# Four transposes of TensorE moved behind the next slot's first projection

## The chip, the cores and the metric

The kernel runs on one core of one Trainium2 chip. The metric is the device time of one execution in microseconds (us), from the chip's own timing. A core has five engines that run side by side, each with its own list of instructions: TensorE (PE in the profile, with PEld for its weight loads), VectorE (DVE), ScalarE (ACT), GpSimd (POOL) and SyncE (SP), which here issues the transfers from memory. They are held in step by semaphores alone: an instruction that waits holds up everything behind it on its engine.

## The reference

One decoder layer on x of 2 x 256 tokens by 512. It has three parts, each followed by an addition and a layer norm: a state space block (Mamba-2 style), a cross attention to 2 x 512 context rows, and a mixture of three experts. The change is in the first, which in short is:

```
h = x * rsqrt(mean(x*x) + eps) * norm_w
gate, hBC, dt = split(h @ in_proj_w.T)          # 8192, 8192 + 2*1024, 128
hBC = silu(causal_conv(hBC, conv_w, conv_b))    # 4 taps
hid, B, C = split(hBC)                          # 128 heads of 64, 8 groups of 128
dt = softplus(dt + dt_bias)
M = (C B^T) * L      per head, within chunks of 128 tokens; L from the running sum of -exp(A_log) * dt
y = M @ (hid * dt) + (what the chunk before hands on) + Dp * hid
y = group_rmsnorm(y * silu(gate)) * gnorm_w     # 8 groups of 1024 channels
out = x + y @ out_proj_w.T
```

All of it is float32; matrix products of that precision are made as three products of split operands (high times high, low times high, high times low).

## The kernel before

The block works through 8 groups (g) of 1024 channels. A group has 8 tiles (u = 0 to 7) of 128 channels, two heads each, and all 512 tokens lie along the free axis. Time within a group is cut into 9 slots (s = 0 to 8), and the groups overlap: a tile u goes through its steps in the slots u+1 to u+4, so that slot s works on tile s-1 (its convolution, and the turn of it into token order), s-2 (its heads' matrices), s-3 (gating, splitting) and s-4 (output projection) at once. `at.tile(k)` gives the group and the tile that is k slots behind. A slot of TensorE in the middle of a group is, in this order:

- `project(g, 2s)`: 12 matmuls of 128x512 into one bank, the values `hid` of tile s-1 (L889)
- `project(g, 2s+1)`: 12 more, its gate (L889)
- `out_proj` of tile s-4: 12 matmuls (L970)
- `within` of tile s-2: 24 small matmuls (L954, L959), which need `mix_heads`, `to_tokens` and GpSimd's `off_mat` of that tile, and the y of the tile before taken out of its bank
- `transposes` of tile s-1: four turns of `hid` into the bank `tr_ps` (L938), which need `hid` (ScalarE, L448) and the bank emptied by `to_tokens` of the tile before

Each of the other engines has its own order, written out by hand too. VectorE in a slot: `within`'s scaling and addition of tile s-3 (L698), `mix_heads` of tile s-2 (L690), the convolution of tile s-1 (three steps, L659), two weight splits `split_lo` (L649), `low_wo` of tile s-3 (L704), `to_tokens` of tile s-1 (`hc` L676, `hcd` L681), which waits for the transposes, and the odd rows' differences for a later tile (L712). GpSimd: `gated_y` of tile s-3 (L359), behind VectorE's L698; `off_matrix` of tile s-2 (L352); `low_y` (L364) and `add_sq` (`sq_sum`, L371) of tile s-3, the last behind ScalarE's square. ScalarE: first tap of the convolution (L434), a weight split (L426), `y_hi` of tile s-3 (L474), behind `gated_y`; `wo_hi` (L467), the gate's activation (L459), another weight split, the activation of `hid` (L448), the square (L479), and absolute values (L485). In the slots 4 and 0 it also makes four exponentials of 128x1024 (L492), with a table load ahead of them and one behind them. SyncE refills weights and rows behind semaphores of these engines.

The first slots of group 0 are written out by hand; from slot 4 on a loop runs over the groups 0 to 6, and the last group is written out again. The slots below are numbered from 0, so the sixth slot is s = 5, and the tile that it turns is u = 4.

Of the kernel before, what the change touches and what calls it, by code (L numbers as in the profile page):

```python
# [44 lines left out]
class Slot:  # L45
# [4 lines left out]
    def tile(self, k):  # L50
# [3 lines left out]
        u += SLOTS  # L54
        return (self.before, u) if self.before is not None and u < U else None
WR = 3
TERMS = ((0, 0), (1, 0), (2, 0), (0, 1), (1, 1), (0, 2))
Q_RUNS = ((0, 3), (3, 2), (5, 1))
ROWS = len(TERMS) * AD
MROWS = 3 * REP  # L60
# [11 lines left out]
class EarlyInputs:  # L72

    def __init__(self, nc, ctx):
# [17 lines left out]
        self.k_st = [ctx.enter_context(nc.sbuf_tensor(f"k_st{i}", [P, CT], BF16)) for i in range(RING)]  # L92
        self.k_parts_d = nc.dram_tensor("k_parts_d", [len(TERMS), AD, KVH, CT], BF16).ap()
        self.ones_set = ctx.enter_context(nc.semaphore("ones_set"))
# [17 lines left out]
def ssm_block(nc, A, x_acc, early):  # L112
# [4 lines left out]
    with ExitStack() as ctx:  # L117
        def sb(name, shape, dt=F32):
            return ctx.enter_context(nc.sbuf_tensor(name, shape, dt))

        def sem(name):
            return ctx.enter_context(nc.semaphore(name))
# [25 lines left out]

        w_raw = sb("w_raw", [P, WR, 2, KD, P])
        w_hi = sb("w_hi", [P, WR, KD, P], F32R)  # L150
        w_lo = sb("w_lo", [P, WR, KD, P], F32R)
        wo_raw = sb("wo_raw", [P, 2, 2, D])
# [52 lines left out]
        h_split = sem("h_split"); h_low = sem("h_low"); s_const = sem("s_const"); s_chan = sem("s_chan"); s_x = [sem(f"s_x{t}") for t in range(TT)]; s_wdt = sem("s_wdt")  # L205
        w_loaded = [sem(f"w_loaded{i}") for i in range(WR)]
        w_hi_done = sem("w_hi_done"); w_lo_done = sem("w_lo_done")
# [26 lines left out]
        def _(sp):  # L234
# [7 lines left out]
            def load_w(g, j):  # L242
                sp.dma_start(w_raw[:, j % WR], A["w_main"][bass.ds(g * PAIRS + j, 1)].rearrange(
                    "a p j k o -> (a p) j k o")).then_inc(w_loaded[j % WR], 16)

# [84 lines left out]
            for part, done in enumerate((early.k_part1, early.k_part2, early.k_part3)):  # L330
                sp.wait_ge(done, NB)
                for i, (_, kj) in enumerate(TERMS):
                    if kj == part:
# [538 lines left out]
        def _(pe):  # L872
# [13 lines left out]
            def products(ps, n):  # L886
                for k in range(KD):
                    for i, (w, h) in enumerate(((w_hi, h_hi), (w_hi, h_lo), (w_lo, h_hi))):
                        ins = nc.tensor.matmul(ps[:], w[:, n % WR, k, :], h[:, k, :], start=k == 0 and i == 0,  # L889
                                               stop=k == KD - 1 and i == 2)  # L890
                ins.then_inc(proj_ready, 1)

            def project(g, n):
                pe.wait_ge(w_lo_done, HV * g + n + 1)
                if n == 0:
                    pe.wait_ge(conv_done, (U + 2) * g + 1)
                elif n == 1:
                    pe.wait_ge(gate_done, U * g + 1)
                elif n == 3:
                    pe.wait_ge(conv_done, (U + 2) * g + 2 + 1)  # L900
                elif n % 2:
                    pe.wait_ge(gate_done, U * g + (n - 3) // 2 + 1)
                else:
                    u = (n - 2) // 2
                    pe.wait_ge(conv_done, (U + 2) * g + (u + 2 if u else 1) + 1)
                products(proj_ps[n % 2], n)
# [10 lines left out]
            def off_products(g, first=False):  # L917
                if not first:
                    pe.wait_ge(hcd_done, U * g + 1)
                for b in range(NB):  # L920
                    early_s, late_t = slice(b * EB, b * EB + P), slice(b * EB + P, (b + 1) * EB)
                    ins = nc.tensor.matmul(tr_ps[:, (NB + b) * P:(NB + b + 1) * P], bT[:, early_s], cT[:, late_t],
                                           start=True, stop=True)
                ins.then_inc(cb_ready, 1)

            def transposes(g, u, before):
                if u:
                    pe.wait_ge(hcd_done, U * g + u)
                elif before is not None:
                    pe.wait_ge(hcd_done, U * before + U)  # L930
                if u == 1 or before is None:
                    pe.wait_ge(cb_done, 2 * g + 2)
                    if before is not None:
                        pe.wait_ge(ms_done, before + 1 + 1)
                pe.wait_ge(hid_ready, (U + 2) * g + 3 + u + 1)
                for c in range(TT):
                    cols = slice(c * P, (c + 1) * P)
                    ins = nc.tensor.transpose(tr_ps[:, cols], hid[:, u % 2, cols], ident[:])  # L938
                ins.then_inc(tr_ready, 1)

            def within(g, u):
                if u == 0:
                    pe.wait_ge(cb_done, 2 * g + 1)
                else:
                    pe.wait_ge(within_done, U * g + u)
                pe.wait_ge(hc_done, U * g + u + 1)
                pe.wait_ge(m_done, U * g + u + 1)
                pe.wait_ge(off_mat_done, U * g + u + 1)
                pe.wait_ge(hcd_done, U * g + u + 1)
                for c in range(TT):  # L950
                    cols = slice(c * P, (c + 1) * P)
                    for hh in range(2):
                        rows = slice(hh * HD, (hh + 1) * HD)
                        nc.tensor.matmul(y_ps[rows, cols], hc[:, u % 2, c, rows], m_mat[:, 2 * u + hh, cols],  # L954
                                         start=True, stop=c % 2 == 0)
                    if c % 2:
                        for hh in range(2):
                            rows = slice(hh * HD, (hh + 1) * HD)
                            ins = nc.tensor.matmul(y_ps[rows, cols], hcd[:, u % 2, c // 2, rows],  # L959
                                                   off_mat[:, u % 2, hh, c // 2, :], start=False, stop=True)  # L960
                ins.then_inc(y_ready, 1)

            def out_proj(g, u):
                pe.wait_ge(wo_lo_done, U * g + u + 1)
                pe.wait_ge(y_lo_done, U * g + u + 1 + 1)
                for t in range(TT):
                    if u == 0:
                        pe.wait_ge(out_added, TT * g + t + 1)
                    for i, (y, w) in enumerate(((y_hi, wo_hi), (y_hi, wo_lo), (y_lo, wo_hi))):
                        ins = nc.tensor.matmul(out_ps[t][:], y[:, u % 2, t * P:(t + 1) * P], w[:, u % 2, :],  # L970
                                               start=u == 0 and i == 0, stop=u == U - 1 and i == 2)
                    if u == U - 1:
                        ins.then_inc(out_ready, 1)
                if u < U - 1:
                    ins.then_inc(out_step, 1)

            def sums(g, more):
                pe.wait_ge(hcd_done, U * g + U + (1 if more else 0))
                pe.wait_ge(sq_done, U * g + U + 1)
                for t in range(TT):  # L980
                    ins = nc.tensor.matmul(tr_ps[:, t:t + 1], sq_sum[:, t * P:(t + 1) * P], ones[:, 0:1],
                                           start=True, stop=True)
                if not more:
                    ins.then_inc(ss_ready, 1)

            def slot(at):
                s, g = at.s, at.g
                if at.new:
                    project(g, 2 * s)
                if s == 2 and at.before is not None:  # L990
                    sums(at.before, at.new)
                if at.new and s == 2:
                    off_products(g)
                if at.new:
                    project(g, 2 * s + 1)
                if s == 3 and at.before is not None:
                    out_proj(at.before, U - 1)
                elif s != 2 and at.tile(4):
                    out_proj(*at.tile(4))
                if at.tile(2):  # L1000
                    within(*at.tile(2))
                if at.new and s == 1:
                    pair_products(g, at.before)
                if at.tile(1):
                    transposes(*at.tile(1), at.before)

            pe.wait_ge(h_low, KD)
# [72 lines left out]
def attention_ffn_block(nc, A, x_acc, early):  # L1080
# [4 lines left out]
    with ExitStack() as ctx:  # L1085
# [107 lines left out]
        def _(sp):  # L1193
            sp.wait_ge(early.ones_set, RING)
            sp.wait_ge(early.k_out, 16 * len(TERMS))
            load_keys(sp, early, 0)
# [679 lines left out]
```

## Time and profile before

| | |
|---|---|
| median of 3 runs | 1037.15 us (1036.95 to 1037.44) |
| profiled execution, its own time | 1037.66 us |
| span of its profile, first to last instruction | 1035.9 us |
| mean granted TensorE clock | 0.981 of full speed |
| TensorE, VectorE, ScalarE, GpSimd busy | 94%, 80%, 60%, 47% of the span |
| a group of the state space block | some 92 us; eight of them end at about 785 us |

The span is 1.8 us shorter than the execution's own time, and that execution 0.5 us longer than the median. Times in the timelines count from the start of the span. A row of a timeline gives the start, the duration, the engine, the line in the kernel, the operation, output and inputs, and the count; in brackets stands the idle time of the engine just before, and who ended it. Matmuls overlap in their pipeline: what counts is the distance of their starts, not the duration of one.

### The profile page before, as it was taken

How to read it: one execution, taken by the hardware profiler on the slowest of the kernel's cores; microseconds unless marked ns; L12 is line 12 of the kernel's file. 1: busy time of each engine (PE TensorE's matmuls, PEld its weight loads, DVE VectorE, ACT ScalarE, POOL GpSimd, SP SyncE). 2: the span in 40 equal slices, each digit the busy share in tenths (PEclk: the TensorE clock that was granted, in tenths of full speed). 3: DMA queues.
4: the chain of work that ended last, by engine and by line, in shares of the span. 5: the costliest groups of instructions: out<-in, count | busy, mean ns of one | idle time of the engine just before them, and what ended most of it. 6: DMA issues, size and time to landing. Idle time of an engine off the chain costs nothing. (4 is left out here: it accounts for less than half of the span.)

```text
span 1035.9 us, 19058 instructions
## 1 busy us (share of the span) xinstructions
PE 971.9 (94%) x5858; PEld 724.6 (70%) x5858; DVE 829.4 (80%) x1341; ACT 620.1 (60%) x1067; POOL 486.8 (47%) x365
## 2 busy tenths in 40 slices
PE   5589999999999999999999999999999799998997
PEld 4467877878787878778787877888876133336876
DVE  6998979989897997989799888989755777746454
ACT  4587677585757757575866667576632256672320
POOL 1045635644563655465456545545663025563321
PEclk9899999999999999999999999999999689999999
DMA  5555444434443444435344434445202434420001
GB/s 185 175 182 171 148 129 138 155 128 135 147 167 124 139 160 134 141 122 174 113 150 151 162 115 149 142 142 225 72 11 88 102 108 128 128 83 0 2 1 41
DMA packets 44369, 128.52 MB, mean 124 GB/s; under 512 B 6864, under 2 KB 9520, under 8 KB 43184
## 3 DMA queue, kind: packets, MB, share of 16 engines
q1 hardware_dynamic: 44336, 128.11, 37.7%
q8 instruction: 18, 0.29, 0.1%
q14 instruction: 15, 0.12, 0.0%
HBM read 123.40 MB, written 4.59 MB: 124 GB/s over the span
## 5 line engine op out<-in xcount | busy, mean ns | idle before, releaser
L359 POOL TENSOR_TENSOR y_tmp<-y_tmp,gate 128x512 f32<-128x512 f32 x64 | 130.3, 2036 | 222.4 <-DVE y_tmp L698 222.4
L889 PE MATMUL proj_ps<-h_hi,w_hi 128*128 128x512 f32 x568 | 229.9, 405 | 0.6 <-DVE w_lo L649 0.6
L659 DVE SCALAR_TENSOR_TENSOR conv_acc<-proj_ps,conv_w,conv_acc 128x510 f32<-128x510 f32 (+2 forms) x237 | 176.6, 745 | 61.5 <-ACT conv_acc L434 38.0
L889 PE MATMUL proj_ps<-h_hi,w_lo 128*128 128x512 f32 x568 | 222.3, 391 | 0.0
L889 PE MATMUL proj_ps<-h_lo,w_hi 128*128 128x512 f32 x568 | 222.0, 391 | 0.0
L434 ACT ACTIVATE conv_acc<-proj_ps,conv_b,conv_w 128x512 f32<-128x512 f32 x79 | 61.4, 777 | 161.7 <-PE proj_ps L889 161.3
L649 DVE TENSOR_TENSOR w_lo<-w_raw,w_hi 128x512 fp32r<-128x512 f32 x144 | 136.4, 969 | 13.0 <-ACT w_hi L426 13.0
L889 PEld LDWEIGHTS proj_ps<-h_hi,w_lo 128*128 128x128 f32 x568 | 106.9, 188 | 24.0
L889 PEld LDWEIGHTS proj_ps<-h_hi,w_hi 128*128 128x128 f32 x568 | 107.0, 188 | 22.9 <-issue 1.2
L889 PEld LDWEIGHTS proj_ps<-h_lo,w_hi 128*128 128x128 f32 x568 | 107.3, 189 | 20.2
L352 POOL TENSOR_TENSOR off_mat<-off_mat,cb_off 128x512 f32<-128x512 f32 x64 | 82.8, 1294 | 60.6 <-DVE cb_off L725 60.6
L371 POOL TENSOR_TENSOR sq_sum<-sq_sum,sq 128x512 f32<-128x512 f32 x56 | 79.1, 1412 | 64.3 <-ACT sq L479 64.3
L1417 DVE TENSOR_REDUCE nmax<-max_ps 128x1 f32<-128x512 f32 x128 | 82.5, 686 | 24.1 <-PE max_ps L1588 22.9
L970 PE MATMUL out_ps<-wo_hi,y_hi 128*128 128x512 f32 x256 | 99.9, 390 | 0.0
L970 PE MATMUL out_ps<-wo_lo,y_hi 128*128 128x512 f32 x256 | 99.6, 389 | 0.0
L970 PE MATMUL out_ps<-wo_hi,y_lo 128*128 128x512 f32 x256 | 99.6, 389 | 0.0
L364 POOL TENSOR_TENSOR y_lo<-y_tmp,y_hi 128x512 fp32r<-128x512 f32 x64 | 86.6, 1353 | 22.5 <-ACT y_hi L474 22.5
L1363 ACT ACTIVATE probs<-sc_ps 128x1024 f32<-128x1024 f32 x64 | 65.5, 1025 | 42.0 <-PE sc_ps L1609 40.9
L704 DVE SCALAR_TENSOR_TENSOR wo_lo<-wo_raw,gnorm,wo_hi 128x512 fp32r<-128x512 f32 x64 | 86.4, 1350 | 5.1 <-ACT wo_hi L467 5.1
L426 ACT CAST w_hi<-w_raw 128x512 fp32r<-128x512 f32 x144 | 87.3, 608 | 0.0
L954 PE MATMUL y_ps<-m_mat,hc 128*64 128x128 f32 x1024 | 81.0, 279 | 4.8 <-DVE hcd L681 2.8
L485 ACT ACTIVATE m_mat<-m_mat,acs_tok 128x128 f32<-128x128 f32 x256 | 80.1, 389 | 1.9 <-DMA m_mat<-acs_rows 1.9
(278 smaller groups left out, 1730.9 us busy)
## 6 DMA issues: line engine op xcount, KB each, us to landing
w_raw<-in_w_main SPq DMA_DIRECT2D x72, 512.0 KB, 3.3
m_mat<-acs_rows SPq DMA_DIRECT2D x64, 512.0 KB, 5.1
wo_raw<-in_w_out SPq DMA_DIRECT2D x32, 512.0 KB, 3.3
off_mat<-exp_acs SPq DMA_DIRECT2D x64, 256.0 KB, 4.2
w<-in_w SPq DMA_DIRECT2D x6, 1024.0 KB, 5.3
early_space<-in_ctxT SPq DMA_DIRECT2D x1, 2048.0 KB, 8.8
k_parts_d<-k_parts SPq DMA_DIRECT2D x6, 256.0 KB, 2.9
k_st<-k_parts_d SPq DMA_DIRECT2D x8, 192.0 KB, 4.6
```

Of the source, the lines that this page charges most:

```text
L352: nc.gpsimd.tensor_tensor(off_mat[:, u % 2], off_mat[:, u % 2], cb_off[:].unsqueeze(1).to_broadcast([P, 2, NB, P]), ALU.mult).then_inc(off ...
L359: nc.gpsimd.tensor_tensor(y_tmp[:, u % 2, :], y_tmp[:, u % 2, :], gate[:, u % 2, :], ALU.mult).then_inc(gated, 1)
L364: nc.gpsimd.tensor_tensor(y_lo[:, u % 2, :], y_tmp[:, u % 2, :], y_hi[:, u % 2, :].bitcast(F32), ALU.subtract).then_inc(y_lo_done, 1)
L426: nc.scalar.copy(w_hi[:, n % WR].rearrange("p k o -> p (k o)"), w_raw[:, j % WR, n % 2].rearrange("p k o -> p (k o)")).then_inc(w_hi_done, 1)
L485: ins = nc.scalar.activation(m_mat[:, 2 * u, cols], m_mat[:, 2 * u, cols], ACT.Abs, scale=-1.0, bias=acs_tok[:, c, bass.ds(g * HG + 2 * u, ...
L649: nc.vector.tensor_tensor(w_lo[:, n % WR].rearrange("p k o -> p (k o)"), w_raw[:, n // 2 % WR, n % 2].rearrange("p k o -> p (k o)"), w_hi[ ...
L659: ins = nc.vector.scalar_tensor_tensor(acc[:, :, k:], src[:, :, :SEQ - k], conv_w[:, col, KC - 1 - k], acc[:, :, k:], ALU.mult, ALU.add)
L704: nc.vector.scalar_tensor_tensor(wo_lo[:, u % 2, :], wo_raw[:, u // 2 % 2, u % 2, :], gnorm[:, bass.ds(g * U + u, 1)], wo_hi[:, u % 2, :]. ...
L889: ins = nc.tensor.matmul(ps[:], w[:, n % WR, k, :], h[:, k, :], start=k == 0 and i == 0, stop=k == KD - 1 and i == 2)
L954: nc.tensor.matmul(y_ps[rows, cols], hc[:, u % 2, c, rows], m_mat[:, 2 * u + hh, cols], start=True, stop=c % 2 == 0)
L970: ins = nc.tensor.matmul(out_ps[t][:], y[:, u % 2, t * P:(t + 1) * P], w[:, u % 2, :], start=u == 0 and i == 0, stop=u == U - 1 and i == 2)
L1417: nc.vector.tensor_reduce(nmax[:, s, t, 2 * m + i:2 * m + i + 1], max_ps[:, i, :], AX.X, ALU.max, negate=True).then_inc(smax_done, 1)
```

## The change

In every group the transposes of tile u = 4 are left out at the end of slot 5 and issued in slot 6, between its first projection (n = 12) and its second (n = 13). The function is the same, with the same waits; its arguments come from `at.tile(2)`, which in slot 6 is that tile. Every other engine's order stays as it was.

```diff
 WR = 3
+LATE_TURN = 5
...
                 if at.new:
                     project(g, 2 * s)
+                if s == LATE_TURN + 1:
+                    transposes(*at.tile(2), at.before)
                 if s == 2 and at.before is not None:
                     sums(at.before, at.new)
...
                 if at.new and s == 1:
                     pair_products(g, at.before)
-                if at.tile(1):
+                if at.tile(1) and s != LATE_TURN:
                     transposes(*at.tile(1), at.before)
```

## Rows read from the trace of the kernel before

**Rows 1.** The page's first part: busy time, share of the span, instructions.

```profile
PE 971.9 (94%) x5858; PEld 724.6 (70%) x5858; DVE 829.4 (80%) x1341; ACT 620.1 (60%) x1067; POOL 486.8 (47%) x365
```

**Rows 2.** Waits of TensorE, 81 to 731 us: total, times, longest.

```profile
PE tr_ps L938 <- ACT hid L448: 13.9, 21, 0.9
```

**Rows 3.** Timeline of TensorE in group 3, slots 5 and 6.

```profile
363.17 0.39 PE L959 MATMUL y_ps<-off_mat,hcd 128*64 128x128 f32 x4
364.41 0.66 PE L938 MATMUL tr_ps<-ident,hid 128*128 128x128 f32 x4 [0.85 <-ACT hid L448]
364.82 0.48 PE L889 MATMUL proj_ps<-h_hi,w_hi 128*128 128x512 f32 x1
...
373.19 0.66 PE L954 MATMUL y_ps<-m_mat,hc 128*64 128x128 f32 x8
...
374.65 0.66 PE L938 MATMUL tr_ps<-ident,hid 128*128 128x128 f32 x4
```

**Rows 4.** Timeline of TensorE in slot 1 of the next group.

```profile
415.70 0.66 PE L938 MATMUL tr_ps<-ident,hid 128*128 128x128 f32 x4 [0.88 <-ACT hid L448]
```

**Rows 5.** Timeline of VectorE in group 3, slots 3 to 6.

```profile
347.75 1.21 DVE L690 TENSOR_TENSOR m_mat<-m_mat,cb 128x1024 f32<-128x1024 f32 x1
...
351.31 0.68 DVE L649 TENSOR_TENSOR w_lo<-w_raw,w_hi 128x512 fp32r<-128x512 f32 x1
...
353.61 1.77 DVE L704 SCALAR_TENSOR_TENSOR wo_lo<-wo_raw,gnorm,wo_hi 128x512 fp32r<-128x512 f32 x1
355.31 0.68 DVE L676 TENSOR_TENSOR hc<-tr_ps,dt_tok 128x512 f32<-128x512 f32 x1
...
359.48 2.52 DVE L659 SCALAR_TENSOR_TENSOR conv_acc<-proj_ps,conv_w,conv_acc 128x510 f32<-128x510 f32 x3 [0.58 <-ACT conv_acc L434]
...
365.21 0.69 DVE L676 TENSOR_TENSOR hc<-tr_ps,dt_tok 128x512 f32<-128x512 f32 x1
...
367.62 1.21 DVE L690 TENSOR_TENSOR m_mat<-m_mat,cb 128x1024 f32<-128x1024 f32 x1
...
375.45 0.69 DVE L676 TENSOR_TENSOR hc<-tr_ps,dt_tok 128x512 f32<-128x512 f32 x1
```

**Rows 6.** Timeline of ScalarE in group 3, slots 5 and 6.

```profile
363.73 0.63 ACT L448 ACTIVATE hid<-conv_acc 128x512 f32<-128x512 f32 x1
...
372.24 0.63 ACT L448 ACTIVATE hid<-conv_acc 128x512 f32<-128x512 f32 x1
```

**Rows 7.** Timeline of TensorE from slot 0 to 1, where no transposes stand between.

```profile
405.12 0.39 PE L959 MATMUL y_ps<-off_mat,hcd 128*64 128x128 f32 x4
405.43 0.50 PE L889 MATMUL proj_ps<-h_hi,w_hi 128*128 128x512 f32 x1
...
408.33 0.39 PE L889 MATMUL proj_ps<-h_hi,w_hi 128*128 128x512 f32 x1
```

**Rows 8.** Timeline of GpSimd in group 3, slots 3 and 6.

```profile
351.33 1.81 POOL L364 TENSOR_TENSOR y_lo<-y_tmp,y_hi 128x512 fp32r<-128x512 f32 x1
353.51 1.33 POOL L371 TENSOR_TENSOR sq_sum<-sq_sum,sq 128x512 f32<-128x512 f32 x1 [0.37 <-ACT sq L479]
...
369.96 1.29 POOL L352 TENSOR_TENSOR off_mat<-off_mat,cb_off 128x512 f32<-128x512 f32 x1
...
373.47 1.32 POOL L371 TENSOR_TENSOR sq_sum<-sq_sum,sq 128x512 f32<-128x512 f32 x1 [0.97 <-ACT sq L479]
```

**Rows 9.** Timeline of VectorE in group 3, slot 7.

```profile
385.71 0.69 DVE L676 TENSOR_TENSOR hc<-tr_ps,dt_tok 128x512 f32<-128x512 f32 x1 [0.17 <-PE tr_ps L938]
```

**Rows 10.** Timeline of VectorE in the last group, slots 3 and 6.

```profile
722.33 1.80 DVE L704 SCALAR_TENSOR_TENSOR wo_lo<-wo_raw,gnorm,wo_hi 128x512 fp32r<-128x512 f32 x1
...
743.76 0.69 DVE L676 TENSOR_TENSOR hc<-tr_ps,dt_tok 128x512 f32<-128x512 f32 x1 [1.95 <-PE tr_ps L938]
```

**Rows 11.** Timeline of GpSimd in the last group, slot 3.

```profile
722.30 1.28 POOL L371 TENSOR_TENSOR sq_sum<-sq_sum,sq 128x512 f32<-128x512 f32 x1 [0.45 <-ACT sq L479]
```

**Rows 12.** Timeline of ScalarE in slot 0 of the next group.

```profile
400.85 0.62 ACT L474 CAST y_hi<-y_tmp 128x512 fp32r<-128x512 f32 x1 [0.68 <-POOL y_tmp L359]
```

## The prediction, made before the changed kernel ran

> **What bounds the kernel now.** I read the page's busy times first: TensorE is busy 94% of the span, VectorE 80% [rows 1]. Matmuls are pipelined, so that says only that TensorE is nearly always occupied; what moves the end is where it stands still. The table of waits, over the stretch in which the groups repeat, has one line for TensorE: its transposes (L938) wait for ScalarE's activation of `hid` (L448), 21 times, 13.9 us in all, 0.9 at most [rows 2]. That is three waits in each group, and group 3 (all stretches below are of it unless I say otherwise) shows two of them: 0.85 us ahead of the transposes at 364.41, which is the tile u=4 of the sixth slot, and 0.88 ahead of those at 415.70, the tile u=0 of the next group [rows 3, 4]. The change works on the first. Then I read the timelines of the four engines through that stretch, to see who is next in line.
>
> **What is moved.** Four transposes and their waits go from the end of slot 5 to behind the first projection of slot 6, in all 8 groups. No instruction, byte or DMA is added or taken away, and TensorE issues no DMA. SyncE's loads are asked for behind `y_ready` and the weight splits, which move by 2 us at most, and are used a slot (10.26, below) or more later. Nothing in the new place is waited for anew: the projection n=12 needs the convolution of u=4, which VectorE begins at 359.48 and ends 2.52 later, at 362.00 [rows 5], ahead of TensorE; the `hid` that the transposes need is there at 363.73 + 0.63 = 364.36 [rows 6], and they now come later than that. So the 0.85 us go from this place for certain.
>
> **TensorE's new times.** The last matmuls of `within` start at 363.17 [rows 3]. A projection right behind `within` starts 0.31 after such a row (405.12 to 405.43), and what stands behind its 12 matmuls starts 2.90 after its first (408.33) [rows 7]. So the projection n=12 runs from 363.48, the transposes of u=4 start at 366.38, not 364.41: 1.97 later. Projection n=13 follows 0.41 behind them (364.41 to 364.82) at 366.79. Two projections and the output projection behind them took 8.37 to the start of `within` (364.82 to 373.19); one projection and the output projection are two thirds of that, 5.58 [rows 3]. So TensorE is ready for `within` u=4 at 372.37 and, 1.46 later (373.19 to 374.65), for the transposes of u=5 at 373.83. Before, they started at 374.65. If nothing else held them, a group would gain 0.82.
>
> **What is late next: VectorE.** It takes its work in a written order, and its step behind the transposes, `to_tokens` (`hc`, L676), started at 365.21, 0.80 after them [rows 3, 5], with no idle time before it. Now it starts at 366.38 + 0.80 = 367.18, and VectorE stands still for 1.97. Queued behind it are the odd rows' differences, `within`'s scaling (which starts GpSimd's `gated_y`), `mix_heads`, the convolution of u=5, two weight splits and `low_wo`. `mix_heads` starts 2.41 after `hc` (365.21 to 367.62): now 369.59. I call that time m and count from it, since the chain behind it has no slack that could take up the delay: in slot 6 GpSimd finishes `off_mat` at m + 3.63 (369.96 + 1.29 − 367.62) [rows 5, 8], and ScalarE, which has `gated_y` to wait for and four more steps in its order, ends `hid` of u=5 at m + 5.25 (372.24 + 0.63 − 367.62) [rows 5, 6]. With m = 369.59 these are 373.22 and 374.84. So `within` u=4 waits for `off_mat` from 372.37 to about 373.3, and the transposes of u=5 wait for `hid` until 374.89 (0.05 from the one to the other, as 364.36 to 364.41). Before: 374.65. The whole 0.82 is given back one slot later, and 0.24 more. I take that as settled to ±0.2 per group, since every term is a row.
>
> **Whether the delay of VectorE lives on.** In slots 6 to 8 VectorE was already as full as TensorE: `hc` of u=6 waits only 0.17 for TensorE, 10.26 after the `hc` of u=5 [rows 5, 9]. How fast a late VectorE catches up hangs on what it shares with GpSimd. Row: with `split_lo` (L649) starting at 351.31 and GpSimd's `y_lo` at 351.33, the first took its plain 0.68 and the second 1.81; with `sq_sum` at 353.51 and `low_wo` (L704) at 353.61, GpSimd took 1.33 and VectorE 1.77 [rows 5, 8]. Whichever starts first runs, the other stands still until it is done. The Trainium skill (SBUF — State Buffer, section SBUF: two separate sides) states it as an exclusive lock that the first takes for its whole instruction, with the other fully blocked; by that rule a lead of hundredths decides, and these rows agree. The forecast and the first rival differ by nothing but who starts first.
>
> Slot 3 is a slot in which VectorE is late already (`hc` without a wait), and so the pattern for slots 6 to 8 after the change: from `mix_heads` (347.75) to `low_wo` 5.86, to the next `hc` (355.31) 7.56 [rows 5]. In slots 6 to 8 `sq_sum` starts 5.85 after `mix_heads` (367.62 to 373.47) [rows 5, 8]. So GpSimd would lead `low_wo` by about 0.01. The nearest rows: GpSimd led by 0.03 in the last group (722.30 against 722.33) and went first, `low_wo` took 1.80 [rows 10, 11]; VectorE led by 0.02 (above) and went first. I take GpSimd first, by the sign and by the row for this same pair; the other is likely enough to be a case.
>
> With GpSimd first a slot of late VectorE takes 2.41 + 7.56 to 7.62, about 10.0, against 10.26: the delay shrinks by some 0.26 in a slot. `hc` u=5 comes at 369.59 + 7.59 = 377.18 (+1.73), u=6 at +1.47, u=7 at +1.21. TensorE has room for that in slots 7 and 8: `hid` u=6 ends at 377.18 + 2.41 + 5.25 = 384.84, and TensorE comes to its transposes at 374.89 + 10.26 = 385.15. But in slot 0 ScalarE's `y_hi` u=6, which waits 0.68 for GpSimd and so for VectorE, starts at 400.85 [rows 12], and from there ScalarE's timeline shows no idle time, through exponentials and two table loads, up to the `hid` that the transposes at 415.70 wait for [rows 4]. That chain starts 1.2 later, and those transposes about 1.15. TensorE comes to them 0.24 later, so the wait of slot 1 grows from 0.88 to about 1.8, and TensorE, ScalarE and VectorE go on from there together, 1.15 later. Seven groups hand over to another: 7 × 1.15 = 8.0. In the last group VectorE has room (`hc` u=5 waits 1.95 for TensorE [rows 10]), so a part of the 0.82 may stay: −0.3 by estimate from these rows. Sum: +7.7 us. On the profiled execution's 1037.66 (0.5 over the median) that is 1045.4, on the median of 1037.15 it is 1044.8.
>
> **Rivals.**
> *The delay is shed in slot 6 or 7* (VectorE gets `low_wo` in ahead of `sq_sum`). Then `low_wo` takes about the 0.68 of the split that went first [rows 5], `hc` comes at some m + 6.6, a slot is 9.0 long and the 1.97 are gone within two slots. What stays is the 0.24 of slot 6, seven times: +1.7, less the 0.3 of the last group: 1038.5, within 0.2%. For it: the lead is 0.01. Against it: its sign, and the row of 0.03. It can also be so in some groups and not in others: 1039.5 to 1043.
>
> *The wait simply goes* (faster). If what `to_tokens` sets off were not what `hid` u=5 waits for, 0.82 would stay in each of seven groups and some 0.4 in the last: −6.1, 1031.0. It decides at the 7.45 us between the transposes of u=4 and TensorE's arrival at those of u=5 (366.38 to 373.83): the chain between them must be shorter than that to keep all of it, and than 8.27 (to 374.65) to keep any. The rows give 0.80 + 2.41 + 5.25 + 0.05 = 8.51. The Trainium skill (Perfetto Trace Analysis, section Identifying the Most-Contended Engine) says that kernels generally gain by work on the engine with the highest occupancy, which is TensorE here; by that rule the time would be this rival's. The trace agrees on which engine that is, not yet on the gain.
>
> *The delay does not shrink at all*: 7 × 1.9 = +13, 1050. Against it is slot 3's pattern.
>
> **How the numbers follow.** About 0.2% (2 us) is what a measurement of this kernel can tell from no change. Delay carried over in nearly all groups 0.50; in some of them 0.12; shed 0.23; the wait simply goes, wholly or in part, 0.11; no shrinking 0.04. The time is that of the first, 1044.8, with 1043 to 1046.5 as its own range. The range of 8 in 10 reaches from the lower edge of the shed case, 1036.5, to 1047.0. Slower is the first, the second and the last, less what of them stays under 2 us: 0.65. Same is the shed case and that rest: 0.24. Faster 0.11.
>
> **What would show it.** Step 1: no wait at the transposes of u=4, and a wait of VectorE of about 1.9 us for them once in each group. Step 2: new waits of TensorE in slot 6, for `off_mat` at `within` (about 0.8) and for `hid` at the transposes of u=5. Step 3: the wait at u=0 of the next group near 1.8, groups 1.15 longer. Rival one shows 0.9 to 1.1 there, `low_wo` at about 0.7 in slot 6 or 7, and groups 0.2 longer; the faster one shows no new wait in slot 6. I am wrong if GpSimd's lead of 0.01 turns, or if ScalarE's chain in slot 0 starts from something other than `gated_y`.

## The result, and the profile after

The changed kernel takes 1043.69 us (median of 4 runs, 1043.42 to 1044.53), the kernel before in the same comparison 1037.05: a ratio of 1.0067, with a 95% interval of 1.0051 to 1.0083. It is slower by 6.6 us; 7.7 were forecast. The profiled execution took 1043.42, its span is 1041.6. Line numbers behind L56 are one higher than before, and those behind the moved call three; in the kernels of the experiments they shift in the same way by the lines that an edit adds.

The waits of TensorE from 81 to 740 us (total, times, longest), where before there was one line [rows 2]:

```profile
PE tr_ps L939 <- ACT hid L449: 13.3, 14, 1.7
PE y_ps L955 <- POOL off_mat L353: 6.4, 7, 0.9
```

The waits for `hid` went from 21 to 14, since those of the sixth slot are gone; yet their sum hardly fell, and seven waits for GpSimd's `off_mat` came to them. TensorE's timeline in group 3, slots 5 and 6, and the first tile of the next group (to be held against [rows 3, 4]; group 3 starts 2.6 us later than before, by the loss of the groups ahead of it):

```profile
365.76 0.39 PE L960 MATMUL y_ps<-off_mat,hcd 128*64 128x128 f32 x4
366.08 0.50 PE L890 MATMUL proj_ps<-h_hi,w_hi 128*128 128x512 f32 x1
...
368.98 0.60 PE L939 MATMUL tr_ps<-ident,hid 128*128 128x128 f32 x4
369.34 0.48 PE L890 MATMUL proj_ps<-h_hi,w_hi 128*128 128x512 f32 x1
...
375.97 0.66 PE L955 MATMUL y_ps<-m_mat,hc 128*64 128x128 f32 x8 [0.91 <-POOL off_mat L353]
...
377.43 0.65 PE L939 MATMUL tr_ps<-ident,hid 128*128 128x128 f32 x4
...
419.20 0.65 PE L939 MATMUL tr_ps<-ident,hid 128*128 128x128 f32 x4 [1.62 <-ACT hid L449]
```

The projection starts 0.32 behind `within`, and the transposes 2.90 behind that, without a wait. Then `within` of u=4 stands 0.91 for `off_mat`. From the last matmuls of the earlier `within` to the transposes of u=5 it is 377.43 − 365.76 = 11.67 us; before it was 374.65 − 363.17 = 11.48. So slot 6 has given back all that slot 5 saved, and 0.19 more. And at 419.20 the wait ahead of u=0 is 1.62 instead of 0.88.

VectorE in the same stretch (against [rows 5, 9]):

```profile
367.07 0.75 DVE L705 SCALAR_TENSOR_TENSOR wo_lo<-wo_raw,gnorm,wo_hi 128x512 fp32r<-128x512 f32 x1
369.73 0.69 DVE L677 TENSOR_TENSOR hc<-tr_ps,dt_tok 128x512 f32<-128x512 f32 x1 [1.91 <-PE tr_ps L939]
...
372.10 1.22 DVE L691 TENSOR_TENSOR m_mat<-m_mat,cb 128x1024 f32<-128x1024 f32 x1
...
375.67 0.68 DVE L650 TENSOR_TENSOR w_lo<-w_raw,w_hi 128x512 fp32r<-128x512 f32 x1
...
377.96 1.82 DVE L705 SCALAR_TENSOR_TENSOR wo_lo<-wo_raw,gnorm,wo_hi 128x512 fp32r<-128x512 f32 x1
379.71 0.68 DVE L677 TENSOR_TENSOR hc<-tr_ps,dt_tok 128x512 f32<-128x512 f32 x1
...
389.68 0.68 DVE L677 TENSOR_TENSOR hc<-tr_ps,dt_tok 128x512 f32<-128x512 f32 x1
...
399.64 0.68 DVE L677 TENSOR_TENSOR hc<-tr_ps,dt_tok 128x512 f32<-128x512 f32 x1
```

`to_tokens` (`hc`) waits 1.91 for the moved transposes, and after that waits for TensorE no more in this group: VectorE is late, slot after slot 9.97 and 9.96 apart (379.71, 389.68, 399.64), where it followed TensorE at 10.26 before. `low_wo` takes 1.82. GpSimd (against [rows 8]) shows why:

```profile
374.43 1.28 POOL L353 TENSOR_TENSOR off_mat<-off_mat,cb_off 128x512 f32<-128x512 f32 x1
375.67 1.82 POOL L365 TENSOR_TENSOR y_lo<-y_tmp,y_hi 128x512 fp32r<-128x512 f32 x1
377.95 1.29 POOL L372 TENSOR_TENSOR sq_sum<-sq_sum,sq 128x512 f32<-128x512 f32 x1 [0.45 <-ACT sq L480]
```

`sq_sum` starts at 377.95, `low_wo` at 377.96, and `low_wo` takes 1.07 longer than the 0.75 of slot 5, beside the 1.29 of `sq_sum`. That race was lost before the change too; slot 6 then (`sq_sum` in [rows 8]):

```profile
373.57 1.76 DVE L704 SCALAR_TENSOR_TENSOR wo_lo<-wo_raw,gnorm,wo_hi 128x512 fp32r<-128x512 f32 x1
```

`sq_sum` led by 0.10 there, and `low_wo` took 1.76. So the change did not bring the stretched `low_wo`; it made VectorE late, so that the stretch is no longer hidden. Two steps earlier the order is the other way: VectorE's split and GpSimd's `y_lo` share the start of 375.67, and it is `y_lo` that takes 1.82. ScalarE at the end of the chain (against [rows 6, 12]):

```profile
376.72 0.63 ACT L449 ACTIVATE hid<-conv_acc 128x512 f32<-128x512 f32 x1
...
404.49 0.62 ACT L475 CAST y_hi<-y_tmp 128x512 fp32r<-128x512 f32 x1 [1.56 <-POOL y_tmp L360]
...
418.52 0.63 ACT L449 ACTIVATE hid<-conv_acc 128x512 f32<-128x512 f32 x1
```

`y_hi` of slot 0 waits 1.56 for GpSimd instead of 0.68, and the `hid` of the next group's u=0 comes late by it.

### The profile page after: what moved, and what is told of

Read it like the earlier page. It is cut to its first block and busy times, and to the rows that moved or that the text cites. A ratio compares the mean times of both kernels' runs of the same rounds, so it can differ in the third digit from the quotient of the medians.

```text
span 1041.6 us, 19051 instructions
## 1 busy us (share of the span) xinstructions
PE 970.4 (93%) x5858; PEld 723.1 (69%) x5858; DVE 815.5 (78%) x1341; ACT 619.4 (59%) x1067; POOL 500.4 (48%) x365
## 5 line engine op out<-in xcount | busy, mean ns | idle before, releaser
L650 DVE TENSOR_TENSOR w_lo<-w_raw,w_hi 128x512 fp32r<-128x512 f32 x144 | 124.2, 873 | 23.4 <-ACT w_hi L427 23.4
L365 POOL TENSOR_TENSOR y_lo<-y_tmp,y_hi 128x512 fp32r<-128x512 f32 x64 | 101.4, 1584 | 29.3 <-ACT y_hi L475 29.3
L475 ACT CAST y_hi<-y_tmp 128x512 fp32r<-128x512 f32 x64 | 39.8, 621 | 106.7 <-POOL y_tmp L360 106.7
L705 DVE SCALAR_TENSOR_TENSOR wo_lo<-wo_raw,gnorm,wo_hi 128x512 fp32r<-128x512 f32 x64 | 89.5, 1399 | 5.1 <-ACT wo_hi L468 5.1
```

Source lines behind the costliest of these rows:

```text
L365: nc.gpsimd.tensor_tensor(y_lo[:, u % 2, :], y_tmp[:, u % 2, :], y_hi[:, u % 2, :].bitcast(F32), ALU.subtract).then_inc(y_lo_done, 1)
L650: nc.vector.tensor_tensor(w_lo[:, n % WR].rearrange("p k o -> p (k o)"), w_raw[:, n // 2 % WR, n % 2].rearrange("p k o -> p (k o)"), w_hi[ ...
L705: nc.vector.scalar_tensor_tensor(wo_lo[:, u % 2, :], wo_raw[:, u // 2 % 2, u % 2, :], gnorm[:, bass.ds(g * U + u, 1)], wo_hi[:, u % 2, :]. ...
```

## The experiments

Eight more kernels ran, with 4 to 12 executions each; the ratios are to the kernel before, run beside them. A group's length below is the distance of the transposes of u=0 from group 1 to group 7, divided by six: 92.22 us before, 93.12 after. VectorE's delay is how much later `mix_heads` (L690) of u=4 starts than in the kernel before, counted from the transposes of u=3.

**Is it GpSimd's lead over `low_wo` that keeps the delay alive?** ScalarE's square, which starts `sq_sum`, is put behind the absolute values in slots 6 to 8 of the changed kernel.

```diff
+SQUARE_LATE = (6, 7, 8)
...
-                if three:
+                if three and s not in SQUARE_LATE:
                     square(*three)
...
+                if at.tile(3) and s in SQUARE_LATE:
+                    square(*at.tile(3))
```

> The changed kernel, with ScalarE's square moved behind its absolute values in slots 6 to 8, so that GpSimd's sum of squares comes about 1 us later and cannot start ahead of VectorE's low_wo. Theory (the delay of VectorE lives on because GpSimd takes the shared resource 0.01 to 0.04 us ahead of low_wo): low_wo takes about 0.75 instead of 1.8, the delay of 1.9 us is gone by slot 7, the wait at the tile u=0 of the next group falls from 1.6 to 0.9 to 1.1, and the kernel takes 1037.5 to 1039. Rival (VectorE is full and carries the delay whoever goes first): the time stays at 1043 to 1044.5, and the wait at u=0 at 1.6.

Measured: 1038.18 us, ratio to before 1.0010 (1.0002 to 1.0019). VectorE, group 3, slots 5 to 7:

```profile
367.79 0.69 DVE L680 TENSOR_TENSOR hc<-tr_ps,dt_tok 128x512 f32<-128x512 f32 x1 [1.89 <-PE tr_ps L942]
...
376.03 0.74 DVE L708 SCALAR_TENSOR_TENSOR wo_lo<-wo_raw,gnorm,wo_hi 128x512 fp32r<-128x512 f32 x1
376.69 0.68 DVE L680 TENSOR_TENSOR hc<-tr_ps,dt_tok 128x512 f32<-128x512 f32 x1
...
386.53 0.69 DVE L680 TENSOR_TENSOR hc<-tr_ps,dt_tok 128x512 f32<-128x512 f32 x1 [0.21 <-PE tr_ps L942]
```

And TensorE, at the next tile and at u=0 of the next group:

```profile
374.03 0.66 PE L958 MATMUL y_ps<-m_mat,hc 128*64 128x128 f32 x8 [0.92 <-POOL off_mat L354]
...
416.52 0.66 PE L942 MATMUL tr_ps<-ident,hid 128*128 128x128 f32 x4 [0.88 <-ACT hid L450]
```

VectorE is as late as in the changed kernel (1.89), and slot 6 gives back its share as there (0.92). But `low_wo` takes 0.74, the next `hc` comes 8.90 later instead of 9.98, and the one behind it waits for TensorE again. The wait at u=0 is back at 0.88, the group at 92.36. So of the 0.90 that a group lost, 0.76 came through the lost race for `low_wo`, and the other 0.14 is near the 0.19 of slot 6. The rival falls.

The same edit on the kernel before is the control.

> The kernel before, with ScalarE's square behind its absolute values in slots 6 to 8, as in the earlier run on the changed kernel. Theory (in the kernel before VectorE's to_tokens follows TensorE there, and low_wo's 1 us of waiting is hidden): no change, 1036.5 to 1038. Rival (the later square is good for any order of the transposes, so that run showed nothing of the delay): 1030 to 1034.

Measured: 1036.86, ratio 0.9995 (0.9986 to 1.0004). No change: the group is 92.24. VectorE, slot 7:

```profile
383.81 0.74 DVE L707 SCALAR_TENSOR_TENSOR wo_lo<-wo_raw,gnorm,wo_hi 128x512 fp32r<-128x512 f32 x1
385.74 0.69 DVE L679 TENSOR_TENSOR hc<-tr_ps,dt_tok 128x512 f32<-128x512 f32 x1 [1.18 <-PE tr_ps L941]
```

`low_wo` is a microsecond shorter here too, and `hc` waits 1.18 for TensorE instead of 0.17 [rows 9]: where VectorE is not late, the lost race costs nothing.

**Is it VectorE's lateness alone, whatever TensorE does?** In the kernel before, with TensorE untouched, VectorE copies a 128x128 table five times into a buffer that nobody reads, ahead of `to_tokens` in slot 5.

```diff
+                if s == 5:
+                    for i in range(DELAY):          # DELAY = 5
+                        if i:
+                            dve.wait_ge(delay_step, DELAY * g + i)
+                        nc.vector.tensor_scalar(delay[:], ident[:], 1.0, None, ALU.mult).then_inc(delay_step, 1)
+                    dve.wait_ge(delay_step, DELAY * g + DELAY)
                 if one:
                     to_tokens(*one)
```

> The kernel before, with TensorE's order untouched, and five added copies of 128x128 on VectorE in slot 5 just ahead of to_tokens, each waiting for the one before it: extra work of about 2 us, as long as the wait that the change puts there. Theory (what costs is VectorE's delay alone): the group loses as in the changed kernel, 0.9 us each, TensorE's wait at u=0 of the next group is 1.6 to 1.7, and the kernel takes 1042.5 to 1045. Rival (the cost lies in TensorE's new order): at most what the delay itself takes where nothing hides it, 1037 to 1039.

Measured: 1048.26, ratio 1.0101 (1.0085 to 1.0116). That is more than the theory's range, 1042.5 to 1045, and far from the rival's. VectorE, and below it TensorE from slot 5 on:

```profile
370.69 2.37 DVE L778 TENSOR_SCALAR delay<-ident 128x128 f32<-128x128 f32 x5
373.29 0.69 DVE L678 TENSOR_TENSOR hc<-tr_ps,dt_tok 128x512 f32<-128x512 f32 x1 [0.24 <-DVE delay L778]
```

```profile
369.96 0.66 PE L946 MATMUL tr_ps<-ident,hid 128*128 128x128 f32 x4 [0.87 <-ACT hid L450]
...
379.54 0.66 PE L962 MATMUL y_ps<-m_mat,hc 128*64 128x128 f32 x8 [0.72 <-POOL off_mat L354]
...
422.75 0.66 PE L946 MATMUL tr_ps<-ident,hid 128*128 128x128 f32 x4 [1.62 <-ACT hid L450]
```

The copies and their waits took 2.6 us, not the 2 that I had meant, and `mix_heads` came 2.50 later. With the first wait (0.87) still in place, the waits for `off_mat` and at u=0 arise as in the changed kernel. The group is 93.73, 1.51 longer: the changed kernel's 0.90 for a delay of 1.88, and 0.61 for 0.62 more. The size was mine to miss, the mechanism stands.

**How far may the transposes be moved?** They are put inside the projection n=12, behind 3, 6 or 9 of its 12 matmuls.

```diff
             def products(ps, n, turn=None):
                 for k in range(KD):
+                    if turn is not None and k == TURN_K:      # 1, 2 or 3
+                        turn()
...
-                if at.new:
-                    project(g, 2 * s)
-                if s == LATE_TURN + 1:
-                    transposes(*at.tile(2), at.before)
+                turn = (lambda: transposes(*at.tile(2), at.before)) if s == LATE_TURN + 1 else None
+                if at.new:
+                    project(g, 2 * s, turn)
```

> The four transposes of the sixth slot's tile stand behind the first 3 of the 12 matmuls of the next slot's first projection, so some 0.8 us behind the matmuls of within and about when hid is ready. Theory (what costs is how late VectorE's to_tokens becomes, nothing else in the move): to_tokens is not late, TensorE's wait of 0.85 is filled with 3 matmuls, groups are 0.6 to 0.7 shorter than in the kernel before, and the kernel takes 1031 to 1033. Rival (moving transposes between or behind the projection's matmuls costs TensorE itself, or any move starts the chain of waits): 1037 or more.

> The same, behind 6 of the 12 matmuls. Theory: to_tokens starts about 0.6 late, VectorE makes that good by 0.29 in each of three slots, no wait of TensorE in slot 6; groups about 0.4 shorter than before, 1033 to 1035. Rival (a delay once there does not shrink): groups 0.3 to 0.5 longer, 1039 to 1041.

> The same, behind 9 of the 12 matmuls. Theory: to_tokens starts about 1.3 late, about 0.4 of that is left at the last tile of the group, and TensorE waits about 0.3 in slot 6; groups 0.2 to 0.3 longer than before, 1038 to 1039.5. Rival (a delay once there does not shrink): 1043 to 1045.

Measured: 1032.05 behind 3 (ratio 0.9949, 0.9936 to 0.9962), 1034.05 behind 6 (0.9966, 0.9953 to 0.9979), 1038.49 behind 9 (1.0012, 1.0002 to 1.0022). `hc` of u=4 on VectorE, group 3, behind 3, 6 and 9 matmuls:

```profile
362.20 0.69 DVE L678 TENSOR_TENSOR hc<-tr_ps,dt_tok 128x512 f32<-128x512 f32 x1
```

```profile
364.73 0.69 DVE L678 TENSOR_TENSOR hc<-tr_ps,dt_tok 128x512 f32<-128x512 f32 x1 [0.51 <-PE tr_ps L942]
```

```profile
366.62 0.69 DVE L678 TENSOR_TENSOR hc<-tr_ps,dt_tok 128x512 f32<-128x512 f32 x1 [1.21 <-PE tr_ps L942]
```

No wait, 0.51, 1.21, and 1.91 in the changed kernel. All three times lie in the theory's ranges, none in the rivals'. The five executions behind 6 matmuls spread from 1032.54 to 1036.86, and the profiled one is the longest, so the distance of 2.0 us from the run behind 3 is not to be leaned on; the lengths of the groups, below, are steadier.

**The same place on TensorE, less delay on VectorE.** In the changed kernel VectorE's odd rows' differences of slot 5 go ahead of `to_tokens`, into its wait.

```diff
-                if one:
+                if one and s != LATE_TURN:
                     to_tokens(*one)
                 if at.new and s in ODD_AT:
...
+                if one and s == LATE_TURN:
+                    to_tokens(*one)
```

> The changed kernel, with VectorE's odd rows' differences of slot 5 (0.87 us) put ahead of to_tokens, so that they fill part of its wait. TensorE's order is that of the changed kernel. Theory: the delay of mix_heads and all behind it shrinks from 1.9 to about 1.1, as with the transposes behind 9 matmuls; 1037.5 to 1039. Rival (the place of the transposes on TensorE sets the time): 1043 to 1044.5.

Measured: 1037.76, ratio 1.0002 (0.9993 to 1.0011), some 6 us less than the changed kernel with TensorE's order the same. VectorE, group 3, slot 5:

```profile
366.14 1.91 DVE L713 TENSOR_SCALAR m_mat<-m_mat,acs_tok 128x128 f32<-128x128 f32 x4
368.12 0.69 DVE L677 TENSOR_TENSOR hc<-tr_ps,dt_tok 128x512 f32<-128x512 f32 x1
...
369.71 1.22 DVE L691 TENSOR_TENSOR m_mat<-m_mat,cb 128x1024 f32<-128x1024 f32 x1
```

The differences lie in the wait, and `mix_heads` starts 1.59 after `hc` instead of 2.37 (369.73 to 372.10 in the changed kernel). It is 1.10 late, the group 92.34.

The runs so far in which ScalarE's square stays in its place, by VectorE's delay (mean of the groups 1 to 6):

| | delay of `mix_heads` u=4, us | length of a group, us |
|---|---|---|
| before | 0 | 92.22 |
| behind 3 matmuls | 0.04 | 91.60 |
| behind 6 | 0.50 | 91.71 |
| whole projection, differences first | 1.10 | 92.34 |
| behind 9 | 1.19 | 92.42 |
| whole projection (the change) | 1.88 | 93.12 |
| TensorE as before, VectorE delayed | 2.50 | 93.73 |

From 0.50 on a group is 91.22 long plus the delay, to 0.02. Where TensorE has its transposes does not appear in it: the last row has them in the old place, wait included. So a delay of 1.00 is break-even with the 92.22 of before; about that much is made good on the way to the next group's u=0, three slots at 0.29 and 0.14 on ScalarE (worked out in the next section), 1.01 in all. The run behind 3 matmuls does not lie on that line: its 91.60 is taken here for TensorE's own length, a gain of 0.62 a group by the wait that is filled. By estimate from these rows the two meet at a delay of 0.38 (91.60 − 91.22); no run stands there.

**A version that beats both.** The turn behind 3 matmuls, at two places: u=4 as above, and u=0, whose wait of 0.88 [rows 4] is left in every kernel so far; it goes behind the first 3 matmuls of slot 2.

```diff
-LATE_TURN = 5
+LATE_TURNS = (1, 5)
...
-                turn = (lambda: ...) if s == LATE_TURN + 1 else None
+                turn = (lambda: ...) if s - 1 in LATE_TURNS and at.new and at.tile(2) else None
...
-                if at.tile(1) and s != LATE_TURN:
+                if at.tile(1) and not (at.new and s in LATE_TURNS):
```

> The transposes behind the first 3 matmuls of the next slot's first projection at two places in each group: the sixth slot's tile as before, and the tile u=0 of the second slot, ahead of which TensorE waits 0.88. Theory (a turn that is moved no farther than its wait lasts does not make VectorE late): 0.6 to 0.7 more in each of seven groups than with the one turn, 1026.5 to 1029. Rival (the wait at u=0 is ScalarE's chain and comes back at the next tile): 1031 to 1033.

Measured: 1028.20, ratio 0.9910 (0.9895 to 0.9925), the fastest of all. The waits of TensorE, 81 to 731 us:

```profile
PE tr_ps L942 <- ACT hid L450: 1.8, 7, 0.3
PE proj_ps L893 <- DVE conv_acc L661: 1.5, 7, 0.2
```

Of the 13.9 us of waits [rows 2] 3.3 are left. The group is 91.05, 0.55 less than with one turn, a little under the 0.6 to 0.7 expected. A new wait of 0.2 for VectorE's convolution stands ahead of a projection; that it is the reason is likely, and no run shows it apart.

## Why the prediction held, and where it missed, point by point

- *TensorE's new times.* The projection 0.32 behind `within` (forecast 0.31), the transposes 2.90 behind that, and no wait there: as forecast.
- *VectorE late by 1.97.* It waited 1.91. The experiments with 3 to 12 matmuls and the delay without a move show that this lateness is the cause, and that nothing else in the move costs.
- *Slot 6 gives back 0.82 and 0.24 more.* It gave back all, and 0.19 more. One part of this step missed: a wait for `hid` at the transposes of u=5 was forecast behind the one for `off_mat`, and there is none. `off_mat` ended at 375.71 and `within` started at 375.97, 0.26 later, where I had put about 0.1; behind that, `hid` (377.35) was just ready. The Trainium skill (Perfetto Trace Analysis, Identifying the Most-Contended Engine) has the engine with the highest occupancy worked on first. The trace disagrees with the rival that goes with it: TensorE's wait in slot 5 is gone and the kernel is 6.6 us slower, since VectorE was made late. Behind 3 matmuls, where VectorE is not late, the same wait filled is 5.3 us gained, as the rule would have it.
- *GpSimd first by 0.01.* It led `low_wo` by 0.01 to 0.08 in all 21 slots of the groups 0 to 6, and was first in each; `low_wo` took 1.78 to 1.83. This step was taken at 0.50 against 0.23 for its opposite, and its sign decided between 1038 and 1044: the run with the later square is the other case, 1038.18 against the rival's 1038.5. The lead that was forecast is no larger than the last digit of the rows it was worked out from, so that its sign came out was in part luck. Of the exclusive lock (the Trainium skill, SBUF — State Buffer, SBUF: two separate sides) these rows bear out that the first to start wins. That the other is blocked for the whole instruction is more than they show: by the durations reported `low_wo` grew by 1.07 beside a `sq_sum` of 1.29, some 0.2 less than the whole.
- *The delay shrinks by 0.26 a slot, ScalarE's chain carries 1.15 over.* Here the sum was too large. VectorE's slots were 9.97 long, not 10.0, so 0.29 a slot went, and at u=7 it was 1.06 late, not 1.21 (399.64 − 395.97 − 2.61). From `y_hi` of slot 0 to the `hid` of u=0 ScalarE made good another 0.14 (14.03 from 404.49 to 418.52, 14.17 in the kernel before), where I had allowed 0.05. What came over was 0.90 in a group instead of 1.15, and the wait at u=0 is 1.62 instead of 1.8; seven groups are 6.3 instead of 8.0.
- *The last group −0.3.* Its transposes of u=7 are 0.35 nearer to those of u=0 than before. With the 6.3 that makes 5.95; the two profiled executions differ by 5.8 (1043.42 − 1037.66), the medians by 6.6.

## What to carry to other kernels

A wait of the bounding engine may be filled by moving the waiting step back, but the step's consumer on another engine becomes late by whatever goes beyond the wait: move the step by what the wait lasts, not by what is convenient, and read the consumer's row for idle time ahead of it first. Here 3 matmuls gained 5.3 us and 12 lost 6.6. Where two engines run at nearly the same beat, a delay of the one is paid back only at the difference of the beats (10.26 against 9.97 us), so count the slots until the next place where it comes due: here a delay of 0.5 us still gained, and one of 1.2 no longer did.

## What the runs showed of the hardware

The lead with which one of VectorE and GpSimd goes ahead of the other can be very small: with 0.01 us between the starts (377.95 and 377.96) the later one took 1.82 instead of 0.75, beside the 1.29 of the first. It shows as a longer duration, not as idle time ahead of the instruction, so a table of waits does not list it. Here the loser's cost was moved out of the way by letting the engine that feeds its rival come to it a microsecond later, as ScalarE's square did for `sq_sum`; no instruction was added or taken away for it.
